# Expert rows: indirect accumulating transfers into the output in place of stores, gathers and mixing

**Profile.** One profiled execution on the slowest core, in us unless ns is written; L12 is line 12 of the kernel. 1 busy time (PEld: TensorE's weight loads), 2 busy tenths in 40 slices (PEclk: granted clock), 3 DMA queues, 4 the chain that ended last, 5 costly groups with the idle time before them and its releaser, 6 DMA issues.

```text
span 1377.4 us, 20259 instructions
## 1 busy us (share of the span) xinstructions
PE 1237.8 (90%) x6638; PEld 973.2 (71%) x6639; DVE 931.5 (68%) x1407; ACT 722.5 (52%) x1736; POOL 92.6 (7%) x143
## 2 busy tenths in 40 slices
PE   2999998989899898989948999999999999999980
PEld 1467776767677676767834446698998989889870
DVE  7232339989898998989898982345466554566663
ACT  2245558668576767767664621244445444454550
POOL 5000000000000000000000004000000000000005
PEclk9999999999999999999977999999999999999995
DMA  6011020110302011020132006335465554656736
GB/s 226 2 46 36 17 89 27 61 44 15 100 15 88 25 46 57 14 88 17 62 116 73 0 1 237 93 111 179 137 207 172 169 171 146 195 175 217 226 118 197
DMA packets 153819, 138.16 MB, mean 100 GB/s; under 512 B 25138, under 2 KB 126820, under 8 KB 151588
## 3 DMA queue, kind: packets, MB, share of 16 engines
q1 hardware_dynamic: 150148, 125.22, 28.9%
q0 software_dynamic: 3616, 12.23, 2.6%
HBM read 122.54 MB, written 12.78 MB: 98 GB/s over the span
## 4 chain that ended last, share of the span: by engine, by line
PE 80%; DVE 10%; issue 4%; ACT 3%; POOL 2%; DMA 1%; DVEq 0%; POOLq 0%; ACTq 0%; SPq 0%
PE K L1373 12%; PE K L1381 12%; PE T L1554 10%; PE K L1554 10%; PE S L1562 8%; PE S L1391 4%; PE Y L1418 3%; PE S L1444 3%; PE R L1487 2%; PE K L1327 2%; PE Y L1562 2%; PE T L1435 2%; DVE work L799 2%; PE K L1435 2%; PE T L1359 2%
## 5 line engine op out<-in xcount | busy, mean ns | idle before, releaser
L1025 DVE TENSOR_TENSOR w_part<-ffn,w_part 128x1536 fp32r<-128x1536 f32 x91 | 159.8, 1756 | 91.0 <-ACT w_part L1277 90.5
L1373 PE MATMUL K<-work 128*128 128x257 f32 x768 | 179.8, 391 | 0.0
L1381 PE MATMUL K<-work 128*128 128x512 f32 x384 | 170.1, 593 | 0.0
L1166 ACT ACTIVATE work<-work 128x124 f32<-128x124 f32 x512 | 157.7, 391 | 18.4 <-DVE work L805 12.8
L1373 PEld LDWEIGHTS K<-work 128*128 128x128 f32 x768 | 146.6, 197 | 24.2 <-ACT work L1129 3.4
L1554 PE MATMUL T<-xgT,w_part 128*128 128x256 f32 (+1 forms) x1056 | 155.9, 297 | 3.3 <-DVE xgT L1031 3.3
L1554 PEld LDWEIGHTS T<-xgT,w_part 128*128 128x128 f32 x1056 | 148.6, 189 | 14.4 <-issue 6.1
L1554 PE MATMUL K<-xgT,w_part 128*128 128x256 f32 (+1 forms) x1056 | 155.2, 296 | 0.0
L1277 ACT CAST w_part<-ffn 128x1536 fp32r<-128x1536 f32 x91 | 134.1, 1475 | 27.7 <-PE Y L1562 27.3
L1554 PEld LDWEIGHTS K<-xgT,w_part 128*128 128x128 f32 x1056 | 145.8, 190 | 0.0
L805 DVE TENSOR_TENSOR_SCAN work<-work 128x2048 f32<-128x2048 f32 x32 | 141.4, 4419 | 0.9 <-ACT work L1166 0.3
(11 more groups left out here) (189 smaller groups left out, 1768.6 us busy)
## 6 DMA issues: line engine op xcount, KB each, us to landing
ffn<-in_L_ffn_Wg SPq DMA_DIRECT2D x91, 256.0 KB, 2.9
ffn<-in_L_ffn_Wu SPq DMA_DIRECT2D x91, 256.0 KB, 3.2
ffn<-in_L_ffn_Wd SPq DMA_DIRECT2D x91, 256.0 KB, 3.7
work<-bc_scratch SPq DMA_DIRECT2D x16, 1024.0 KB, 4.8
work<-in_ctx SPq DMA_DIRECT2D x32, 384.0 KB, 3.5
ffn<-slot_rows SPq DMA_DIRECT2D x9, 768.0 KB, 4.5
slot_outs<-y_out SPq DMA_DIRECT2D x8, 512.0 KB, 3.4
x_sb<-in_x SPq DMA_DIRECT2D x2, 1024.0 KB, 7.0
```

The costliest lines, as they stand in the source:

```text
L1025: dve.tensor_tensor(w_part[:, c % WS, 1, :, :], w_raw[:, c % WS, :, :], w_part[:, c % WS, 0, :, :], ALU.subtract).then_inc(w_low, 1)
L1166: act.activation(later(decay[:, n, :]), later(dt[:, m, :]), ACT.Exp, scale=A_sb[:, m, n:n + 1]).then_inc(decay_ready, 1)
L1373: ins = mm(KV[m % 2][:, 0:N], k_w_sb[:, c, m * P:(m + 1) * P], ctxT[:, p, c, 0:N], start=(c == 0), stop=(c == CB - 1))
L1381: ins = mm(KV[n % 2][:, :], ctxT[:, p, c, n * P:(n + 1) * P], v_w_sb[:, c, :], start=(c == 0), stop=(c == CB - 1))
```

**Old kernel.**

| | us |
|---|---|
| median of three runs | 1380.95 |
| the profiled execution | 1379.18 |
| its span in the profile | 1377.4 |
| TensorE busy | 1237.8 (90%) |
| VectorE busy | 931.5 (68%) |
| ScalarE busy | 722.5 (52%) |
| GpSimd busy | 92.6 (7%) |

**Reference program.**

```python
x = x + cross_attention(layernorm(x), ctx)
x = x + state_space(layernorm(x))
h = layernorm(x)
logits = h @ gate_w
top_v, top_i = top_k(logits, 2)
top_p = softmax(top_v)
combine = zeros(T, E).at[arange(T)[:, None], top_i].add(top_p)
d = einsum('tei,eih->teh', silu(h @ Wg[e]) * (h @ Wu[e]), Wd[e])
expert_out = einsum('te,teh->th', combine, d)
shared = silu(h @ Sg) * (h @ Su) @ Sd
out = x + expert_out + shared
```

**Modification.** The stores by slot, the gathers and the mixing are gone. `out` is written early with the sum of x and the shared part, from `x_sb`. Each expert gets an order of all tokens in DRAM, pairs of a token number and a weight, with the tokens of that expert first: 64 indirect transfers (8 experts, 8 tiles) write them, and one more copies the head of each order behind its end; at the start eight transfers zero that part. In each job a pair load brings token numbers and weights, VectorE turns the numbers into integers and scales `y_out` by the weights, and GpSimd adds the rows into `out` with three indirect transfers that accumulate. Rows beyond an expert's own have weight zero. The scaling of a job's rows stands in the next job, after its fifth chunk; that of the last job behind the loop.

```diff
+    EROW = -(-T // JR) * JR
...
-            def store(j, stored):
-                base = job_value(sp, 1, j, T * K - 1)
-                sp.wait_ge(D_evac, TT + j * JT + JT)
-                sp.dma_start(yd_dram[bass.ds(base, JFULL * P), :].rearrange("(i p) d -> p i d", p=P), y_out[:, 0:JFULL, :]).then_inc(stored, 16)
-                sp.dma_start(yd_dram[bass.ds(base + JFULL * P, JREST), :], y_out[0:JREST, JFULL, :]).then_inc(stored, 16)
+            def load_pair(j):
+                base = job_value(sp, 4, j, (E - 1) * EROW + EROW - JR)
+                at_least(sp, y_scaled, j * JT)
+                sp.dma_start(job_pair[:, 0:JFULL, :],
+                             order_dram[bass.ds(base, JFULL * P), :].rearrange("(i p) w -> p i w", p=P)).then_inc(pair_loaded, 16)
+                sp.dma_start(job_pair[0:JREST, JFULL, :],
+                             order_dram[bass.ds(base + JFULL * P, JREST), :]).then_inc(pair_loaded, 16)
 
 
             count = job_count(sp)
@@ -569,20 +586,23 @@
             load_rows(job_value(sp, 1, 0, T * K - 1))
             load_job(0, WS, WS + AHEAD)
             next_rows(0)
+            for i in range(TT):
+                sp.wait_ge(D_evac, i + 1)
+                sp.dma_start(out_tok[:, i, :], x_sb[:, i, :]).then_inc(out_begun, 16)
             load_job(0, WS + AHEAD, NI + AHEAD)
+            sp.wait_ge(ordered, E * TT * 16)
+            sp.wait_ge(ext_copied, 16)
+            load_pair(0)
             with sp.Fori(1, count) as j:
                 load_job(j, AHEAD, WS + AHEAD)
-                store(j - 1, y_stored)
                 next_rows(j)
                 load_job(j, WS + AHEAD, NI + AHEAD)
-            store(count - 1, last_stored)
-            for i in range(TT):
-                sp.wait_ge(mixed, 2 * (i + 1))
-                sp.dma_start(out_tok[:, i, :], x_sb[:, i, :]).then_inc(stored, 16)
-            sp.wait_ge(stored, TT * 16)
+                load_pair(j)
...
+            sp.wait_ge(all_landed, 1)
+            sp.wait_ge(out_begun, TT * 16)
             sp.wait_ge(bc_stored, TT * 16)
             sp.wait_ge(over_zeroed, 16)
-            sp.wait_ge(last_stored, 32)
+            sp.wait_ge(ext_zeroed, E * 16)
...
             pool.wait_ge(decay_zero, 1)
             pool.dma_start(xs_dram[T * K:SLOTS, :].rearrange("(p r) d -> p (r d)", p=P),
                            decay.rearrange("p n t -> p (n t)")).then_inc(over_zeroed, 16)
+            EXT = EROW - T
+            order_e_rows = order_dram.rearrange("(e n) w -> e n w", e=E)
+            for e in range(E):
+                pool.dma_start(order_e_rows[e, T:EROW, :].rearrange("(p r) w -> p (r w)", p=P),
+                               decay[:, 0, 0:2 * EXT // P]).then_inc(ext_zeroed, 16)
...
-            pool.wait_ge(last_stored, 32)
-            for i in range(TT):
-                for k in range(K):
-                    pool.indirect_dma_start(out=y_got[:, i, k, :], out_offset=None, in_=yd_dram[0:T * K, :],
-                                            in_offset=bass.IndirectOffsetOnAxis(ap=slot[:, k, i:i + 1], axis=0),
-                                            bounds_check=T * K - 1).then_inc(got[i // 2], 16)
+            pool.iota(tok, [[P, TT]], base=0, channel_multiplier=1, allow_small_or_imprecise_dtypes=True).then_inc(cst_ready, 1)
+            pool.iota(e_at, [[EROW, E]], base=0, channel_multiplier=0, allow_small_or_imprecise_dtypes=True).then_inc(cst_ready, 1)
+            pool.wait_ge(order_ready, 1)
+            for e in range(E):
+                for i in range(TT):
+                    pool.indirect_dma_start(out=order_dram[:, :],
+                                            out_offset=bass.IndirectOffsetOnAxis(ap=order_at[:, i, e:e + 1], axis=0),
+                                            in_=pair[:, i, e, :], in_offset=None, bounds_check=E * EROW - 1).then_inc(ordered, 16)
+            pool.wait_ge(ordered, E * TT * 16)
+            pool.wait_ge(ext_zeroed, E * 16)
+            pool.dma_start(order_e_rows[:, T:EROW, 0:1], order_e_rows[:, 0:EXT, 0:1], allow_slow_non_contiguous=True).then_inc(ext_copied, 16)
+
+            pool.wait_ge(out_begun, TT * 16)
+            pool.wait_ge(jobs_ready, 1)
+            count = job_count(pool)
+
+            def add_job(j):
+                all_rows, all_added = (j + 1) * 2, j * (JT * 16)
+                tile_scaled = [j * JT + t + 1 for t in range(JT)]
+                pool.wait_ge(cst_ready, 1)
+                if not is_int(j, 0):
+                    pool.wait_ge(gated, j * JT)
+                pool.wait_ge(rows_ready, all_rows)
+                if not is_int(j, 0):
+                    pool.wait_ge(added, all_added)
+                for t, (_, rows) in enumerate(JTILES):
+                    pool.wait_ge(y_scaled, tile_scaled[t])
+                    pool.tensor_tensor(gate[:, t:t + 1], ones[:, 0:1], ones[:, 0:1], ALU.mult).then_inc(gated, 1)
+                    pool.indirect_dma_start(out=out_rows[:, :],
+                                            out_offset=bass.IndirectOffsetOnAxis(ap=job_rows[0:rows, t:t + 1], axis=0),
+                                            in_=y_out[0:rows, t, :], in_offset=None, bounds_check=T - 1,
+                                            compute_op=ALU.add).then_inc(added, 16)
+
+            add_job(0)
+            with pool.Fori(1, count) as j:
+                add_job(j)
+            pool.wait_ge(added, count * (JT * 16))
+            pool.tensor_tensor(gate[:, JT:JT + 1], ones[:, 0:1], ones[:, 0:1], ALU.mult).then_inc(all_landed, 1)
...
-            dve.tensor_scalar(jobs[:, 0, :], job_e, float(E - 1), None, ALU.min)
+            link(dve.tensor_scalar(job_e, job_e, float(E - 1), None, ALU.min))
+            dve.scalar_tensor_tensor(jobs[:, 4, :], job_e, float(EROW), job_c, ALU.mult, ALU.add)
+            dve.tensor_copy(jobs[:, 0, :], job_e)
             dve.tensor_copy(jobs[:, 2, 0:1], job_in[:, E - 1:E])
             dve.tensor_copy(jobs[:, 3, :], job_t)
             link(dve.tensor_copy(jobs[:, 1, :], job_b))
             dve.engine_nop().then_inc(jobs_ready, 1)
+
+            dve.wait_ge(cst_ready, 6)
+            to_e = tok.unsqueeze(2).to_broadcast([P, TT, E])
+
+            def per_i(v):
+                return v.unsqueeze(1).to_broadcast([P, TT, E])
+
+            dve.tensor_copy(pair[:, :, :, 0], to_e)
+            link(dve.tensor_tensor(slot_e, slot_e, per_i(off), ALU.subtract))
+            link(dve.tensor_tensor(order_e, to_e, slot_e, ALU.subtract))
+            link(dve.tensor_tensor(order_e, order_e, per_i(cnt), ALU.add))
+            link(dve.tensor_tensor(slot_e, slot_e, order_e, ALU.subtract))
+            link(dve.tensor_tensor(slot_e, slot_e, mask, ALU.mult))
+            link(dve.tensor_tensor(order_e, order_e, slot_e, ALU.add))
+            link(dve.tensor_tensor(order_at, order_e, per_i(e_at), ALU.add))
...
             for n in range(NB + 2, 2 * NB):
                 shared_hidden(n)
+
+            dve.wait_ge(wexp_done, 1)
+            link(dve.tensor_scalar_add(wsum, wexp, 1.0))
+            link(dve.reciprocal(wgt[:, 0, :], wsum))
+            link(dve.tensor_tensor(wgt[:, 1, :], wgt[:, 0, :], wexp, ALU.mult))
+            for k in range(K):
+                last = dve.tensor_tensor(pick[:, k, :, :], pick[:, k, :, :],
+                                         wgt[:, k, :].unsqueeze(2).to_broadcast([P, TT, E]), ALU.mult)
+            link(last)
+            dve.tensor_tensor(pair[:, :, :, 1], pick[:, 0, :, :], pick[:, 1, :, :], ALU.add).then_inc(order_ready, 1)
             shared_add(4)
             shared_add(5)
...
-            dve.wait_ge(wexp_done, 1)
-            link(dve.tensor_scalar_add(wsum, wexp, 1.0))
-            link(dve.reciprocal(wgt[:, 0, :], wsum))
-            link(dve.tensor_tensor(wgt[:, 1, :], wgt[:, 0, :], wexp, ALU.mult))
-
             count = job_count(dve)
 
-            dve.engine_nop().then_inc(y_stored, 32)
-            with dve.Fori(0, count) as j:
+            def scale_out(j):
+                dve.wait_ge(pair_loaded, (j + 1) * 32)
+                dve.tensor_copy(job_rows[:, 0:JFULL], job_pair[:, 0:JFULL, 0]).then_inc(rows_ready, 1)
+                dve.tensor_copy(job_rows[0:JREST, JFULL:JT], job_pair[0:JREST, JFULL:JT, 0]).then_inc(rows_ready, 1)
+                for t, (_, rows) in enumerate(JTILES):
+                    dve.tensor_scalar(y_out[0:rows, t, :], y_out[0:rows, t, :], job_pair[0:rows, t, 1:2], None,
+                                      ALU.mult).then_inc(y_scaled, 1)
+
+            def job(j):
                 for c in range(NI):
                     n = j * NI + c
                     dve.wait_ge(silu_done, n + 1)
@@ -1065,25 +1151,27 @@
                     dve.tensor_tensor(hT[:, c % 3, 1, 0:JR], h_full[:, c % 2, 0:JR], hT[:, c % 3, 0, 0:JR], ALU.subtract).then_inc(h_low, 1)
                     for ahead in split_at(c):
                         weights_low(j, ahead)
+                    if c == 4 and not is_int(j, 0):
```

(45 more changed lines are left out.)

**Outcome.** Change in run time: +0.98%.

The changed kernel took 1393.65 us (median of four runs, 1392.77 to 1394.28) against 1380.09 us before, also of four runs: a ratio of 1.0098, with a 95% interval of 1.0085 to 1.011. It is slower by about 13.6 us. The profiled execution took 1392.77 us with a span of 1390.6 us, 13.2 us more than the 1377.4 us of before.

What follows compares the result with a forecast made beforehand. The prediction saw four places of effect, three with nothing to hide it, and TensorE setting the pace in the shared feed-forward. It summed 1380.95 + 4.5 + 16 + 4 - 20 = 1385 us, range 1375 to 1397.

Steps and rivals of the forecast that it cites:

- Eight zeroing transfers on the path of the start: Kernel start: eight more GpSimd issues at 0.56 us each before the rstd the first normalisation awaits, about 4.5 us lost.
- The wait for the iotas: Shared feed-forward: VectorE's third hidden product waits for iotas behind sixteen row scatters, delaying TensorE; about 16 us lost.
- VectorE's scaling of a job's output: In each job: three scalings and two short copies on VectorE; 1 us in each of four narrow jobs, wide ones nothing.
- Stores, gathers and mixing gone from the end: After the last eviction: 35.9 us replaced by scaling, three indirect issues and one landing, 15 to 17 us; saving 20.
- The 64 order scatters end in time for the second job's weights: Before the second job: scatters, 82 us at 1.28, should end before its weights are needed, few microseconds to spare.
- The strongest way to the other side: End and narrow jobs: last accumulations land in 5 us, narrow jobs absorb the scaling, giving 1377 us; faster had chance 0.20.

**Why the prediction was right in direction and short in size.**

**Main cause.** The changed kernel took 1393.65 us against 1380.09 us because the change makes VectorE wait, in the shared feed-forward where TensorE sets the pace, for two iotas that GpSimd runs only behind sixteen row scatters. VectorE was idle 14.91 us, TensorE 15.61 us, and TensorE came back at the lower clock. That wait put alone into the kernel before made it 1396.08 us against 1380.94 us; with the iotas moved ahead of the scatters, the changed kernel took 1379.12 us. The prediction named this wait and its place, and forecast 1385 us, slower, with a chance of 0.58.

- *Eight zeroing transfers on the path of the start, 4.5 us forecast.* The first normalisation came 4.3 us later and the first row scatter, 800 us on, 4.1 us. Moving the eight transfers behind GpSimd's rstd operations brought both back to their places of before. Right, with a size at the scatter that holds to some 2 us: in five kernels that all start as the changed one, it stood between 830.13 and 832.25.
- *The wait for the iotas, 16 us forecast.* It cost 18.0 us. The forecast was for TensorE's idle time, the small operations behind the iotas included, and that came out at 15.6 us. What it left out was the clock: behind this idle time TensorE was granted 0.80 of full speed in the mean of the next 10.4 us, and its first eight matmuls took 3.78 us and not 1.89.
- *VectorE's scaling of a job's output, 4 us forecast in four narrow jobs, nothing in wide ones.* It was four times 0.74 to 0.79 us, 3.1 us, and nothing in the wide jobs. Right, with the size 0.9 us too large.
- *Stores, gathers and mixing gone from the end, 20 us saved by forecast.* From the last eviction to the end it was 16.7 us, within the 15 to 17 us estimated, in place of 35.9: a saving of 19.2 us. Right, though the parts differ from the estimate: the accumulations had landed 11.6 us behind the eviction, and 4.7 of the last 5.2 us are a wait of SyncE on TensorE's sequencer that was 0.2 us before.
- *The 64 order scatters end in time for the second job's weights, so nothing is lost there.* The scatters did end in time, but the second job still lost 3.4 us: this step failed, as it took the path to end with the scatters and put the copy behind them at nothing. The scatters began at 867.26 and had landed by 962.56; the copy of single words that follows took 18.2 us for 8 KB. Most of SyncE's loads of the second job's weights stand behind it, and the last weight transfer issued ahead of that wait, right behind the copy, landed after 16.1 us, against 5.5 us with the copy left out. With the iotas early the second job lost 10.3 us, since TensorE came to it 18.9 us earlier and the copy was issued only 12.3 us earlier; with the copy left out as well, and all 64 scatters in place, the second job took 63.02 us, as before the change, and the kernel 1373.93 us.
- *The first job's start.* The prediction had no term for it. TensorE was idle 2.30 us and then slow, 3.9 us in sum. With the early output stores moved into the first job the gap was 0.88 us, but it also varied from none to 2.30 us with the stores in place, so its cause is open.

In sum the terms were forecast at 4.5 + 16 + 4 - 20 = 4.5 us, and measured at 4.07 + 17.96 + 3.90 + 3.36 + 3.07 - 19.16 = 13.2 us in the traces. The 8.7 us between the two are 2.0 for the wait, through the clock behind it, 3.9 for the first job's start, 3.4 for the copy and 0.8 at the end, less 1.4 for the start and the scaling, which cost less than forecast.

The strongest way to the other side was 1377 us, if the last accumulations landed in 5 us and the narrow jobs absorbed the scaling. The last one did land within 4.7 us of its issue, but the narrow jobs were 0.74 to 0.79 us longer each, and 4.7 us of SyncE's last wait came behind the landing. The kernel came near that time, 1379.12 us, by another way: the iotas ahead of the scatters in GpSimd's program.

**What to carry to other kernels.**

When work is taken off the end of a kernel and its preparation put into the middle, price the preparation by each engine's order of work: a constant of 0.15 us stands as late as all that is issued ahead of it, and here it stood behind 20 us of transfers, in front of the engine that TensorE waits for. Put such constants ahead of a run of issues. When a stall is removed, look for the chain that comes due next: here TensorE's stage regained 17.0 us with the iotas early, but the kernel only 14.5 us, as the copy then cost the second job 10.3 us in place of 3.4. And add to the price of a stall the slow restart behind it: 15.6 us of idle time cost 18.0 us here.

**What the runs showed of the hardware.**

- Most indirect scatters of 128 rows held GpSimd for 0.97 us, and 0.30 us lay between two, whether a row was 2 KB or the 8 bytes of an order pair; the 24 accumulating ones took 1.43 to 1.65 us each. The last accumulation had landed 3.2 us after its issue was over.
- A copy of 2048 single words from DRAM to DRAM took 15.2 to 18.6 us from issue to landing in four kernels. In the two where weight transfers of 256 KB were issued right behind it, the last of these landed after 16.1 and 15.0 us; in the four kernels where the same group was issued ahead of the copy, or there was no copy, its last one took 5.5 to 7.7 us.
- At the end of the program SyncE waited 4.7 us on TensorE's sequencer where GpSimd's work ended last, 8.3 us in the two kernels without the copy, and 0.2 us in the kernel before, where transfers of SyncE's own ended last. What fills that time isn't seen.
